# Moving the routing ranks of a decoder layer from the shared expert's columns to the first head of the mLSTM

## The chip, the cores and the metric

The kernel runs on one core of one Trainium2 chip. Times are microseconds (us) of device time for one launch. The engines are TensorE (PE in the profile, with its weight loads as PEld), VectorE (DVE), ScalarE (ACT), GpSimd (POOL) and SyncE (SP). Each has its own instruction stream, and they meet only at semaphores.

## The reference, cut to what matters

The layer has three parts, each added to its input and normalised: attention with 16 heads of 32, an mLSTM with 16 heads over a context, and a mixture of 16 experts (two per token) plus a shared expert. The part around the change is the routing of the third, and the heads of the second:

```python
x = _layernorm(x + attn(x))
x = _layernorm(x + mlstm(q=x, k=ctx, v=ctx))
x = _layernorm(x + ffn(x))

# mLSTM, for each of 16 heads
D = exp(log_D - max_log_D)                  # "decay" in the kernel
C = (q @ k.T / sqrt(dh)) * D                # "weighted"
h = (C / (max(|C.sum(-1)|, exp(-max_log_D)) + EPS)) @ v

# routing
logits = flat @ router_w.T
_, topk_idx = top_k(logits + router_bias, 2)
out = sum over e of combine[:, e] * ((silu(flat @ Wu[e]) * (flat @ Wg[e])) @ Wd[e])
out = out + (silu(flat @ Su) * (flat @ Sg)) @ Sd       # shared expert
```

To run an expert over its own tokens alone, the kernel gives each (token, choice) a place in that expert's list: the number of tokens so far that chose the expert, plus the token's rank among the 128 of its tile. Ranks and totals come from two small matmuls over the 0/1 matrix of choices, one against a triangular matrix and one against ones.

## The kernel before, in words

There are 16 sequences of 256 tokens. One pass of the first stage (a turn) works on three sequences at once, as a software pipeline: `b` is in attention, `y = b - 1` in the mLSTM, `w = b - 2` in the shared expert and the routing. The turns 2 to 14 are a hardware loop on each engine (on VectorE the loop is cut between `back` and `front`, so that the fronts of the turns 3 to 14 lie in it); the turns 0, 1, 15 and the two in which the pipeline empties are written out. In a loop the value that a wait wants is computed in a register, outside it is a constant. After the turns come the routed experts and the last normalisation, which the change leaves alone.

The order within a turn is written by hand, engine by engine. On TensorE: the projections of `b`, transposes, the router's logits, the gates of `y`, then the shared expert's four column blocks `ug(0)` to `ug(3)` (line 1149), the cumulated gates, and the 16 heads of `y`. For each head there is a `decay_mm` (lines 1194 and 1196), a `qk2_mm` (line 1215) and, after every second, an `av2` (lines 1232 and 1236). From head 4 to head 11 each head has two score matmuls `s_mm` of the attention beside it (line 1268). ScalarE turns a `decay_mm` into `decay` (lines 628 and 629). VectorE multiplies it with the head's scores: `weighted` (line 982). From here on w0, w1, ... name this instruction of head 0, 1, ... . In the heads 4 to 11 VectorE also takes two row maxima per head (`max_head`, line 872), and `s_mm` of score k waits for the maximum of score k - 2, since both use one PSUM bank.

The ranks of `w` are computed by `rank` on TensorE (lines 1124 and 1125), between `ug(1)` and `ug(2)`, into PSUM bank 0. VectorE copies them out in `read_ranks` (line 722) and adds them up in `place_own` (lines 736 to 740), ahead of `hidden(3)` (lines 843 and 848), which finishes `hT`, the shared expert's last hidden block. Then `place_chosen` (743, 744) stands behind w0, `place_gaps` (747 to 749) behind w1, `place_pairs` (754 to 758) behind w2 and `place_shares` behind w13. GpSimd scatters the finished pairs to DRAM. `qk2_mm` of head 0 writes bank 0 and so waits for `ranks_read`. `step(...)` issues an instruction and waits until it has finished.

```python
for c in range(1, SC):
    if y is not None and c == 2:
        rank(ranks_of_turn)
    ug(c)
```

Of the kernel before, what the change touches and what calls it, by code (L numbers as in the profile page):

```python
# [17 lines left out]
P = 128  # L18
B, S, D = 16, 256, 512
ST = S // P  # L20
# [9 lines left out]
E, TOPK, F = 16, 2, 256  # L30
FC = F // P
SF = TOPK * F
SC = SF // P
# [89 lines left out]
def attention_and_mlstm(nc, block, x, xT, ctx_in, ctxT, wqkv, wo, gate_w, gate_b, ln_scale, router_w, router_b,  # L123
# [3 lines left out]
    with ExitStack() as ctx:  # L127
# [46 lines left out]
        ones_k = sb("ones_k", [P, HD])  # L174
# [50 lines left out]
        before_sb = sb("before_sb", [P, P])  # L225
# [23 lines left out]
        gw_f = hT[:, 0:2, :].rearrange("p c (a n) -> p (c a) n", n=2 * GR)  # L249

        ps = ctx.enter_context(nc.psum_tensor("ps", [P, 8, 512], F32))
        ranks_of_turn = ps[:, 0, 0:2 * ST * E]


        first_in, late_in = sig("first_in", 12 * 16), sig("late_in", 7 * 16)
# [64 lines left out]

        FIRST_S, MAXIMA_AT = 4, 4 + H // 2
        FIRST_NUM, FIRST_HID = 10, 13
        PLACES_AT, GAP_AT, SHARES_AT = 0, 7, 13

        def scored_beside(h):
            return range(2 * (h - FIRST_S), 2 * (h - FIRST_S) + 2) if FIRST_S <= h < MAXIMA_AT else ()
# [340 lines left out]
        def _(dve):  # L667
# [19 lines left out]
            def turn_of(b, y, w):  # L687
# [28 lines left out]
                def over_e(v):  # L716
                    return v[:, :, :, :].rearrange("p k t e -> p (k t) e")

                def read_ranks(out):

                    wait(dve, ranks_ready, w, 1)
                    nc.vector.tensor_copy(ranks[:, :, :, :], out.rearrange("p (a t e) -> p a t e", a=2, e=E))\
                        .then_inc(ranks_read.sem, 1)
                    wait(dve, ranks_read, w, 1, rest=rest)

                def place_rows():

                    place_own()
                    place_chosen()
                    place_gaps()  # L730
                    place_pairs()

                step = Steps(dve, place_step, w) if w is not None else None
# [8 lines left out]
                def place_chosen():  # L742
                    step(nc.vector.tensor_tensor(by_k(onehot), by_k(onehot), over_k(place), ALU.mult), rest=rest)
                    step(nc.vector.tensor_reduce(picked[:, :, :].rearrange("p k t -> p (k t)"), over_e(scored), AX.X, ALU.add), rest=rest)

                def place_gaps():
                    step(nc.vector.tensor_reduce(pos_f[:, :, :].rearrange("p k t -> p (k t)"), over_e(onehot), AX.X, ALU.add), rest=rest)
                    step(nc.vector.tensor_tensor(best[:, :], picked[:, 0, :], picked[:, 1, :], ALU.max), rest=rest)
                    nc.vector.tensor_tensor(picked[:, :, :], picked[:, :, :],
                                            best[:, :].unsqueeze(1).to_broadcast([P, TOPK, ST]), ALU.subtract).then_inc(gap_done.sem, 1)  # L750
# [143 lines left out]
                def front():  # L894
# [30 lines left out]
                        nc.vector.tensor_tensor(chosen[:, :, :], onehot[:, 0, :, :], onehot[:, 1, :, :], ALU.add).then_inc(chosen_done.sem, 1)  # L925

                    if last:
                        read_ranks(ps[:, 0, 0:2 * ST * E])
                        place_rows()
                    if y is not None:  # L930
                        wait(dve, gates_ready, y, 1)
# [29 lines left out]
                    if y is not None:  # L961
# [4 lines left out]
                        nc.vector.scalar_tensor_tensor(gm_first, gm_hi[:, :].bitcast(F32), lo_sign[:, :], g_max, ALU.mult, ALU.subtract)  # L966
                        nc.vector.scalar_tensor_tensor(gm_rows[0:GR, 2, :], gm_hi[:, P:S].bitcast(F32), lo_sign[:, :], g_max[:, P:S],
                                                       ALU.mult, ALU.subtract).then_inc(g_rows.sem, 1)
                    if w is not None and y is not None:
                        read_ranks(ranks_of_turn)  # L970
                        place_own()
                    if w is not None:
                        hidden(3)
                    if last:
# [1 line left out]
                    if y is not None:  # L976
                        for h in range(H):
                            wait(dve, decay_done, y, h + 1)
                            wait(dve, qk2_ready, y, h + 1)
                            if h >= 4:  # L980
                                wait(dve, av2_pair, y, h // 2 - 1)
                            nc.vector.scalar_tensor_tensor(weighted[:, h % 4, :], ps[:, qk2_bank(h), 0:384], SCALE,  # L982
                                                           decay[:, h % 2, :], ALU.mult, ALU.mult).then_inc(weighted_done.sem, 1)
                            if w is not None and h == PLACES_AT:
                                place_chosen()
                            if w is not None and h == PLACES_AT + 1:
                                place_gaps()
                            if w is not None and h == PLACES_AT + 2:
                                place_pairs()
                            if w is not None and h == SHARES_AT:  # L990
                                place_shares()
                            if b is not None:
                                for k in scored_beside(h):
                                    max_head(k)
                                if h == MAXIMA_AT:
                                    maxima()
                        if b is None:
                            floors()
                            spread()
                    elif b is not None:  # L1000
                        for k in range(H):
                            max_head(k)
                        maxima()
# [74 lines left out]
        def _(pe):  # L1078
# [4 lines left out]
            def body(b, y, w, more):  # L1083
# [34 lines left out]
                                                   start=c == 0, stop=c == KC - 1)  # L1118
                    ins.then_inc(lg_ready.sem, 1)

                def rank(out):
                    wait(pe, chosen_done, w, 1)
                    flat = chosen[:, :, :].rearrange("p t e -> p (t e)")
                    nc.tensor.matmul(out[:, 0:ST * E], before_sb[:, :], flat, start=True, stop=True)
                    nc.tensor.matmul(out[:, ST * E:2 * ST * E], ones_k[:, 0:1].to_broadcast([P, P]), flat, start=True, stop=True)\
                        .then_inc(ranks_ready.sem, 1)

                def turn_qk():
# [44 lines left out]
                    turn_qk()  # L1173
                if w is not None:
                    if b is None and y is None:
                        rank(ps[:, 0, 0:2 * ST * E])
                    for c in range(1, SC):
                        if y is not None and c == 2:
                            rank(ranks_of_turn)
                        ug(c)  # L1180
                    if b is None and y is None:
                        pe.wait_ge(diag_done.sem, 3)
                        nc.tensor.matmul(ps[:, 1, 0:3 * P], ones_k[:, 0:1].to_broadcast([P, P]), sq_flat[:, 0:3 * P],
                                         start=True, stop=True).then_inc(across_ready.sem, 1)
# [14 lines left out]

                def qk2_mm(h):  # L1200
                    if h == 0:
                        if w is not None:
                            wait(pe, ranks_read, w, 1)
                        wait(pe, mq_in, y, 12 * 16)
                        wait(pe, mk_in, y, 12 * 16)
                        if b is not None:
                            wait(pe, rope_done, b, ST)
                        if b is not None:
                            wait(pe, qk_lo_done, b, 1)
                    elif qk2_bank(h) == qk2_bank(h - 1):  # L1210
                        wait(pe, weighted_done, y, h)
                    elif h >= 2:
                        wait(pe, weighted_done, y, h - 1)
                    for t, cols in ((0, slice(0, S)), (1, slice(S, 384))):
                        ins = nc.tensor.matmul(ps[:, qk2_bank(h), cols], mk_stack[:, h, P * t:P * t + P], mq_stack[:, h, P * t:S],  # L1215
                                               start=True, stop=True)
                    ins.then_inc(qk2_ready.sem, 1)
# [30 lines left out]
                def turn_den():  # L1248
                    wait(pe, denT_done, y, 1)
                    if b is not None:  # L1250
                        wait(pe, m_lo_done, b, 1)
                    for t in range(ST):
                        ins = nc.tensor.transpose(ps[:, 7, P * t:P * t + P], denT[:, P * t:P * t + P], id_sb[:, :])
                    ins.then_inc(den_ready.sem, 1)

                def s_mm(k):
                    if k == 0:
                        wait(pe, q_in, b, 12 * 16)
                        wait(pe, k_in, b, 12 * 16)
                        wait(pe, qk_lo_done, b, 2)  # L1260
                        if w is not None:
                            wait(pe, hT_done, w, SC)
                    if k == 0 and y is not None:
                        wait(pe, weighted_done, y, FIRST_S)
                    if k >= 2:
                        wait(pe, smax_done, b, k - 1)
                    for t in range(ST):
                        ins = nc.tensor.matmul(ps[:, 3 + 4 * (k % 2), S * t:S * t + S], q_stack[0:96, k, P * t:P * t + P],  # L1268
                                               k_stack[0:96, k // GQ, :], start=True, stop=True)
                    ins.then_inc(s_ready.sem, 1)  # L1270
# [7 lines left out]
                if y is not None:  # L1278
# [7 lines left out]
                    decay_mm(1)  # L1286
                    for h in range(H):
                        qk2_mm(h)
                        if b is not None:
                            for k in scored_beside(h):  # L1290
                                s_mm(k)
# [491 lines left out]
```

## Time and profile before

| | |
|---|---|
| median of 3 runs | 2021.1 us (2020.28 to 2021.53) |
| the profiled execution, its own time | 2021.1 us |
| its span, first to last instruction | 2019.4 us |
| TensorE busy | 1838.9 us, 91% of the span |
| VectorE busy | 1144.2 us, 57% |
| ScalarE busy | 645.9 us, 32% |
| GpSimd busy | 693.2 us, 34% |
| mean granted TensorE clock | 0.963 |

The span lies 1.7 us under the execution's own time. A timeline row reads: start in us from the span's start, duration in us, engine, line of the kernel, operation, output<-input, shapes, count, and in brackets how long the engine had been idle before it and which instruction ended that. Rows that stand side by side are merged under one count. A start minus the start before it is the pitch; back to back, an instruction's pitch is a little less than its duration.

### The profile page before, as it was taken

To read this page: it belongs to the slowest core of one execution; us is meant where nothing else is said; L and a number is where in the kernel's file an instruction comes from. 1 tells how busy PE (TensorE), PEld (TensorE's weight loads), DVE (VectorE), ACT (ScalarE), POOL (GpSimd) and SP (SyncE) were. 2 spreads that over 40 slices of the span, in tenths; PEclk is the share of its full clock that TensorE was granted. 3 is DMA by queue.
4 is the path that set the end of the run, shared out by engine and by line. 5 is a ranking of instruction groups with operands and counts; after the bars stand their busy time and mean duration, and the time that the engine had idled before them with its cause. 6 is when DMAs were issued, how large, how long until landed. Compare 5 with 4: busy or idle time off the path is not lost. (4 is left out here: it accounts for less than half of the span.)

```text
span 2019.4 us, 35489 instructions
## 1 busy us (share of the span) xinstructions
PE 1838.9 (91%) x11010; PEld 1178.5 (58%) x11011; DVE 1144.2 (57%) x2410; ACT 645.9 (32%) x1358; POOL 693.2 (34%) x754
## 2 busy tenths in 40 slices
PE   3879999999999999999999999998789999999990
PEld 1566675766757676675766657676444444444440
DVE  1467766767677677766767677676432222222225
ACT  0152433434234352433434233351312212211224
POOL 3024233343323424233343323322234444444440
PEclk8789999999999999999999999998899999999995
DMA  8154243443424344242443424332416577565549
GB/s 283 45 127 114 49 122 74 104 115 77 122 63 101 101 91 129 49 122 73 101 116 80 122 63 101 96 81 64 147 47 147 99 212 173 98 132 133 94 74 342
DMA packets 151787, 226.45 MB, mean 112 GB/s; under 512 B 32448, under 2 KB 107200, under 8 KB 149056
## 3 DMA queue, kind: packets, MB, share of 16 engines
q1 hardware_dynamic: 101616, 132.94, 24.9%
q0 software_dynamic: 38336, 92.38, 20.2%
q10 hardware_dynamic: 11792, 0.61, 0.4%
q8 instruction: 21, 0.34, 0.1%
q14 instruction: 22, 0.18, 0.0%
HBM read 94.70 MB, written 48.83 MB: 71 GB/s over the span
## 5 line engine op out<-in xcount | busy, mean ns | idle before, releaser
L1593 PE MATMUL ps<-ug_w,rowsT 128*128 x640 | 292.7, 601 | 8.0 <-SPq L1442 4.6
L482 POOL DMA_INDIRECT routed_ids<-pair_w,pos_w x64 | 64.0, 1001 | 452.1 <-DVE pair_w L768 407.7
L1593 PEld LDWEIGHTS ps<-ug_w,rowsT 128*128 128x128 f32 x640 | 122.9, 193 | 163.8 <-issue 163.8
L1482 POOL DMA_INDIRECT sum_rows<-y_sb,pairs x80 | 127.4, 1592 | 248.2 <-DVE y_sb L1560 119.1
L1087 PE MATMUL ps<-wqkv_sb,xT_sb 128*128 128x256 f32 (+1 forms) x512 | 172.1, 489 | 17.6 <-ACT maskr_sb L530 17.6
L890 DVE RECIPROCAL arden<-ps 128x256 f32<-128x256 f32 x64 | 112.5, 1758 | 113.2 <-PE ps L1337 103.4
L1548 DVE SCALAR_TENSOR_TENSOR silu<-tanh,ps 128x256 f32<-128x256 f32 x80 | 33.7, 421 | 251.8 <-ACT tanh L1503 251.8
L982 DVE SCALAR_TENSOR_TENSOR weighted<-ps,decay 128x384 f32<-128x384 f32 x256 | 140.1, 553 | 62.5 <-PE ps L1215 53.3
L872 DVE TENSOR_REDUCE smax<-ps 128x2 f32<-128x512 f32 x256 | 163.5, 679 | 15.2 <-PE ps L1268 15.2
L628 ACT ACTIVATE decay<-ps,g_col 128x256 f32<-128x256 f32 x256 | 121.6, 475 | 138.2 <-PE ps L1196 100.8
L1503 ACT ACTIVATE tanh<-ps 128x256 f32<-128x256 f32 x80 | 30.8, 385 | 375.4 <-PE ps L1593 375.4
L1612 PE MATMUL ps<-d_w,hidT 128*128 x320 | 150.5, 593 | 0.1
L1087 PEld LDWEIGHTS ps<-wqkv_sb,xT_sb 128*128 128x128 f32 x512 | 96.7, 191 | 91.7 <-issue 69.5
L649 ACT ACTIVATE probs<-ps 128x1024 f32<-128x1024 f32 x128 | 126.3, 1027 | 58.6 <-PE ps L1317 58.1
L1268 PE MATMUL ps<-k_stack,q_stack 96*128 96x256 f32 x512 | 113.9, 329 | 30.4 <-DMA q_stack<-qkT_lo 14.7
L545 ACT COPY hid_sq<-ps 128x320 f32<-128x320 f32 x32 | 13.6, 426 | 388.2 <-PE ps L1087 388.2
L1149 PE MATMUL ps<-x2T,su_sb 128*128 128x256 f32 x512 | 124.5, 386 | 1.9 <-DVE hT L848 1.7
L1149 PE MATMUL ps<-x2T,sg_sb 128*128 128x256 f32 x512 | 120.9, 379 | 0.0
L1373 PE MATMUL ps<-wo_sb,hid_sq 128*128 128x512 f32 x256 | 114.4, 600 | 5.5 <-DVE hid_sq L892 5.5
L495 POOL TENSOR_TENSOR hvar<-hvar,eps_half 128x32 f32<-128x32 f32 x16 | 87.5, 5466 | 84.3 <-DVE hvar L865 84.3
L1232 PE MATMUL ps<-weighted,ctx_sb 128*32 128x256 f32 (+1 forms) x1024 | 109.6, 335 | 5.9 <-issue 4.9
L1348 PE MATMUL ps<-sd_sb,hT 128*128 128x512 f32 x256 | 114.0, 598 | 0.7 <-DVE hT L848 0.7
(253 smaller groups left out, 3608.7 us busy)
## 6 DMA issues: line engine op xcount, KB each, us to landing
q_stack<-qkT_hi SPq DMA_DIRECT2D x128, 128.0 KB, 3.8
mk_stack<-ctxT_hi SPq DMA_DIRECT2D x128, 128.0 KB
mq_stack<-qkT_hi SPq DMA_DIRECT2D x128, 128.0 KB, 2.4
ug_w<-in_expert_ug SPq DMA_DIRECT2D x16, 1024.0 KB, 5.6
xT_sb<-in_xT SPq DMA_DIRECT2D x16, 512.0 KB, 3.4
x_sb<-in_x POOLq DMA_DIRECT2D x16, 512.0 KB, 3.8
ctxT_sb<-in_ctxT POOLq DMA_DIRECT2D x16, 512.0 KB, 3.9
q_stack<-qkT_lo SPq DMA_DIRECT2D x64, 128.0 KB, 4.9
```

The lines of the kernel that those rows point to most:

```text
L628: nc.scalar.activation(decay[:, h % 2, 0:S], ps[:, 1 + h % 2, 0:S], ACT.Exp, bias=g_col[:, 0, h:h + 1])
L649: nc.scalar.activation(probs[:, i % 4, :, :, :].rearrange("p j t s -> p (j t s)"), ps[:, 2 * (i % 2):2 * (i % 2) + 2, :].rearrange("p j n ...
L872: nc.vector.tensor_reduce(smax[:, k, :], ps[:, 3 + 4 * (k % 2), :].rearrange("p (t s) -> p t s", s=S), AX.X, ALU.max).then_inc(smax_done.s ...
L982: nc.vector.scalar_tensor_tensor(weighted[:, h % 4, :], ps[:, qk2_bank(h), 0:384], SCALE, decay[:, h % 2, :], ALU.mult, ALU.mult).then_inc ...
L1087: ins = nc.tensor.matmul(ps[:, 2 * t + lo // 512, 0:hi - lo], xT_sb[:, c, P * t:P * t + P], wqkv_sb[:, c, lo:hi], start=c == 0, stop=c == ...
L1149: ins = nc.tensor.matmul(ps[:, 6 + c % 2, lo:lo + S], wt[:, k, P * c:P * c + P], x2T[:, k, :], start=k == 0, stop=k == KC - 1)
L1268: ins = nc.tensor.matmul(ps[:, 3 + 4 * (k % 2), S * t:S * t + S], q_stack[0:96, k, P * t:P * t + P], k_stack[0:96, k // GQ, :], start=True ...
L1348: ins = nc.tensor.matmul(ps[:, 2 + t, :], hT[:, c, P * t:P * t + P], sd_sb[:, c, :], start=c == 0, stop=c == SC - 1)
L1373: ins = nc.tensor.matmul(ps[:, 6 + t, :], attT[:, c, P * t:P * t + P], wo_sb[:, c, :], start=c == 0, stop=c == KC - 1)
L1482: pool.indirect_dma_start(out=sum_dram, out_offset=bass.IndirectOffsetOnAxis(ap=tables.pairs[:, m, 0:1], axis=0), in_=y_sb[:, m % W, :], i ...
L1593: ins = nc.tensor.matmul(ps[:, 2 + k % 2, :], rowsT[:, k % 2, c, :], ug_w[:, bass.ds(slot, 1), c, :].rearrange("p o n -> p (o n)"), start= ...
L1612: ins = nc.tensor.matmul(ps[:, 4 + k % 2, :], hidT[:, k % 2, f, :], d_w[:, bass.ds(slot, 1), f, :].rearrange("p o d -> p (o d)"), start=f ...
```

## The change

`rank` is moved on TensorE from between `ug(1)` and `ug(2)` to right behind `qk2_mm(0)`, and writes bank 7 in place of bank 0. Bank 7 is where `ug(3)` has been, so `rank` gets a wait for the last `hT`. On VectorE `read_ranks` and `place_own` move from ahead of `hidden(3)` to behind w1; `place_chosen` and `place_gaps` become one and go behind w2; `place_pairs` goes behind w3. `qk2_mm(0)` loses its wait for `ranks_read`; `s_mm(1)` gets it (in the turn without attention `turn_den` does), as these write bank 7 next. The very last turn, which has the routing alone, keeps its order. It applies to 14 turns with all three sequences in work (2 to 15) and to the one with `y` and `w` alone.

```diff
-        PLACES_AT, GAP_AT, SHARES_AT = 0, 7, 13
+        RANKS_AT, PLACES_AT, GAP_AT, SHARES_AT = 1, 1, 7, 13
@@ VectorE, front
-                    if w is not None and y is not None:
-                        read_ranks(ranks_of_turn)
-                        place_own()
                     if w is not None:
                         hidden(3)
@@ VectorE, in the loop over the heads, behind weighted
+                            if w is not None and h == RANKS_AT:
+                                read_ranks(7)
                             if w is not None and h == PLACES_AT:
+                                place_own()
+                            if w is not None and h == PLACES_AT + 1:
                                 place_chosen()
-                            if w is not None and h == PLACES_AT + 1:
-                                place_gaps()
                             if w is not None and h == PLACES_AT + 2:
                                 place_pairs()
@@ TensorE
-                def rank(out):
+                def rank(bank):
                     wait(pe, chosen_done, w, 1)
+                    if bank == 7:
+                        wait(pe, hT_done, w, SC)
...
                     for c in range(1, SC):
-                        if y is not None and c == 2:
-                            rank(ranks_of_turn)
                         ug(c)
...
                     if h == 0:
-                        if w is not None:
-                            wait(pe, ranks_read, w, 1)
...
@@ s_mm
+                    if k == 1 and w is not None:
+                        wait(pe, ranks_read, w, 1)
...
                     for h in range(H):
                         qk2_mm(h)
+                        if w is not None and h == 0:
+                            rank(7)
```

TensorE in the loop's turn, before: the ranks (the two rows with `biased`) stand between the shared expert's second and third block.

```order
L1149 MATMUL ps<-x2T,sg_sb 128x256 x4
L1124 MATMUL ps<-biased,before_sb 128x32
L1125 MATMUL ps<-biased,ones_k 128x32
L73 ISA
L1149 MATMUL ps<-x2T,su_sb 128x256 x4
```

After: the same two rows (now lines 1121 and 1122) stand behind the scores of head 0 (line 1208, was 1215), ahead of the decay of head 2 (line 1189, was 1194).

```order
L1208 MATMUL ps<-mq_stack,mk_stack 128x256
L1208 MATMUL ps<-mq_stack,mk_stack 128x128
L73 REGISTER_ALU
L1121 MATMUL ps<-biased,before_sb 128x32
L1122 MATMUL ps<-biased,ones_k 128x32
L73 ISA
L1189 MATMUL ps<-gm_rows,head_sel 128x384
L1191 MATMUL ps<-maskr_sb,idr_sb 128x2x128
L1208 MATMUL ps<-mq_stack,mk_stack 128x256
```

So the decay of head 2 and the scores of head 1 now come two matmuls later.

VectorE in the loop's turn, before, from the copy of the ranks to w1:

```order
L722 COPY hid_sq<-ps 128x64
L736 TENSOR_TENSOR biased<-hid_sq,filled 128x16
L737 TENSOR_TENSOR filled<-filled,hid_sq 128x16
L738 TENSOR_TENSOR hid_sq<-onehot,logits 128x64
L739 TENSOR_TENSOR biased<-hid_sq,filled 128x16
L740 TENSOR_TENSOR filled<-filled,hid_sq 128x16
L73 REGISTER_ALU
L843 SCALAR_TENSOR_TENSOR gate_sb<-gate_sb,ps 128x256
L848 SCALAR_TENSOR_TENSOR hT<-gate_sb,ps 128x256
L73 REGISTER_ALU
L982 SCALAR_TENSOR_TENSOR weighted<-ps,decay 128x384
```

After, from w1 (line 975 is `weighted` now) to the instructions behind w2:

```order
L975 SCALAR_TENSOR_TENSOR weighted<-ps,decay 128x384
L721 COPY hid_sq<-ps 128x64
L734 TENSOR_TENSOR biased<-hid_sq,filled 128x16
L735 TENSOR_TENSOR filled<-filled,hid_sq 128x16
L736 TENSOR_TENSOR hid_sq<-onehot,logits 128x64
L737 TENSOR_TENSOR biased<-hid_sq,filled 128x16
L738 TENSOR_TENSOR filled<-filled,hid_sq 128x16
L73 REGISTER_ALU
L975 SCALAR_TENSOR_TENSOR weighted<-ps,decay 128x384
L741 TENSOR_TENSOR onehot<-onehot,biased 128x64
L742 TENSOR_REDUCE picked<-hid_sq 128x4
L743 TENSOR_REDUCE pos_f<-onehot 128x4
```

The six instructions of the copy and the sums stand between w1 and w2, where three small ones stood before.

## Rows read from the trace of the kernel before

**Rows 1.** Timeline of TensorE, around the ranks in the turn at 970 us.
```profile
971.75 1.89 PE L1149 MATMUL ps<-x2T,sg_sb 128*128 128x256 f32 x8
973.47 0.30 PE L1124 MATMUL ps<-biased,before_sb 128*128 128x32 f32 x2
...
974.02 1.99 PE L1149 MATMUL ps<-x2T,su_sb 128*128 128x256 f32 x8
```

**Rows 2.** Timeline of VectorE, the end of hidden(0) in that turn.
```profile
973.55 0.42 DVE L848 SCALAR_TENSOR_TENSOR hT<-gate_sb,ps 128x256 f32<-128x256 f32 x1
```

**Rows 3.** Timeline of VectorE, from the ranks' copy to w4, same turn.
```profile
980.34 0.20 DVE L722 COPY hid_sq<-ps 128x64 f32<-128x64 f32 x1
...
981.53 0.17 DVE L740 TENSOR_TENSOR filled<-filled,hid_sq 128x16 f32<-128x16 f32 x1
...
982.18 0.42 DVE L848 SCALAR_TENSOR_TENSOR hT<-gate_sb,ps 128x256 f32<-128x256 f32 x1
982.84 0.56 DVE L982 SCALAR_TENSOR_TENSOR weighted<-ps,decay 128x384 f32<-128x384 f32 x1 [0.24 <-ACT decay L629]
983.31 0.21 DVE L743 TENSOR_TENSOR onehot<-onehot,biased 128x64 f32<-128x64 f32 x1
983.63 0.22 DVE L744 TENSOR_REDUCE picked<-hid_sq 128x4 f32<-128x64 f32 x1
984.11 0.56 DVE L982 SCALAR_TENSOR_TENSOR weighted<-ps,decay 128x384 f32<-128x384 f32 x1 [0.26 <-DVE picked L744]
984.59 0.21 DVE L747 TENSOR_REDUCE pos_f<-onehot 128x4 f32<-128x64 f32 x1
...
985.34 0.56 DVE L982 SCALAR_TENSOR_TENSOR weighted<-ps,decay 128x384 f32<-128x384 f32 x1
...
986.41 0.56 DVE L982 SCALAR_TENSOR_TENSOR weighted<-ps,decay 128x384 f32<-128x384 f32 x1
987.36 0.56 DVE L982 SCALAR_TENSOR_TENSOR weighted<-ps,decay 128x384 f32<-128x384 f32 x1 [0.40 <-PE ps L1215]
```

**Rows 4.** Timeline of ScalarE, tanh of hidden(3), and decay of head 1.
```profile
981.23 0.39 ACT L552 ACTIVATE gate_sb<-ps 128x256 f32<-128x256 f32 x1 [3.07 <-PE ps L1149]
...
983.05 0.38 ACT L629 ACTIVATE decay<-ps,g_col 128x128 f32<-128x128 f32 x1
```

**Rows 5.** Timeline of TensorE, scores of head 0, decay 2, scores 1.
```profile
982.16 0.34 PE L1215 MATMUL ps<-mq_stack,mk_stack 96*128 96x256 f32 x2
982.86 0.44 PE L1194 MATMUL ps<-gm_rows,head_sel 128*128 128x384 f32 x1 [0.35 <-ACT decay L629]
...
983.26 0.35 PE L1215 MATMUL ps<-mq_stack,mk_stack 96*128 96x256 f32 x2
```

**Rows 6.** Timeline of TensorE and VectorE, score matmuls beside head 5, and w6.
```profile
988.57 1.10 PE L1268 MATMUL ps<-k_stack,q_stack 96*128 96x256 f32 x4 [0.15 <-DVE smax L872]
...
991.22 0.56 DVE L982 SCALAR_TENSOR_TENSOR weighted<-ps,decay 128x384 f32<-128x384 f32 x1 [0.45 <-PE ps L1215]
```

**Rows 7.** Timeline of TensorE, the ranks in the turn without attention.
```profile
1404.69 0.30 PE L1124 MATMUL ps<-biased,before_sb 128*128 128x32 f32 x2
...
1405.06 1.11 PE L1149 MATMUL ps<-x2T,su_sb 128*128 128x256 f32 x4
```

**Rows 8.** Timeline of the weight loads, ranks and decay 2, turn at 970.
```profile
973.26 0.41 PEld L1124 LDWEIGHTS ps<-biased,before_sb 128*128 128x128 f32 x2
...
982.86 0.18 PEld L1194 LDWEIGHTS ps<-gm_rows,head_sel 128*128 128x128 f32 x1 [0.50 <-ACT decay L629]
```

**Rows 9.** Timeline of VectorE, w0 and w4 in turn 2 (constant waits).
```profile
203.52 0.56 DVE L982 SCALAR_TENSOR_TENSOR weighted<-ps,decay 128x384 f32<-128x384 f32 x1 [0.31 <-ACT decay L629]
...
207.75 0.56 DVE L982 SCALAR_TENSOR_TENSOR weighted<-ps,decay 128x384 f32<-128x384 f32 x1 [0.82 <-PE ps L1215]
```

**Rows 10.** Busy time of each engine in a stretch of 2 us; PEclk 0.61.
```profile
1072.00:1074.00 2.00, 1.82 (x18) 0.89 (x18) 1.48 (x6) 1.17 (x4) 0.00 (x0) 0.61 0.00 0
```

**Rows 11.** Timeline of VectorE, w4 of the turn at 1057 us.
```profile
1075.03 0.56 DVE L982 SCALAR_TENSOR_TENSOR weighted<-ps,decay 128x384 f32<-128x384 f32 x1 [1.43 <-PE ps L1215]
```

More of the change, by code:

```diff
@@ L251, in attention_and_mlstm @@
         ps = ctx.enter_context(nc.psum_tensor("ps", [P, 8, 512], F32))
-        ranks_of_turn = ps[:, 0, 0:2 * ST * E]
         first_in, late_in = sig("first_in", 12 * 16), sig("late_in", 7 * 16)
@@ L717, in over_e, with read_ranks @@
                     return v[:, :, :, :].rearrange("p k t e -> p (k t) e")
-                def read_ranks(out):
+                def read_ranks(bank):
                     wait(dve, ranks_ready, w, 1)
-                    nc.vector.tensor_copy(ranks[:, :, :, :], out.rearrange("p (a t e) -> p a t e", a=2, e=E))\
+                    nc.vector.tensor_copy(ranks[:, :, :, :], ps[:, bank, 0:2 * ST * E].rearrange("p (a t e) -> p a t e", a=2, e=E))\
                         .then_inc(ranks_read.sem, 1)
@@ L744, in place_chosen @@
                     step(nc.vector.tensor_reduce(picked[:, :, :].rearrange("p k t -> p (k t)"), over_e(scored), AX.X, ALU.add), rest=rest)
-                def place_gaps():
                     step(nc.vector.tensor_reduce(pos_f[:, :, :].rearrange("p k t -> p (k t)"), over_e(onehot), AX.X, ALU.add), rest=rest)
@@ L927, in front @@
                     if last:
-                        read_ranks(ps[:, 0, 0:2 * ST * E])
+                        read_ranks(0)
                         place_rows()
@@ L983, in front @@
                                                            decay[:, h % 2, :], ALU.mult, ALU.mult).then_inc(weighted_done.sem, 1)
+                            if w is not None and h == RANKS_AT:
+                                read_ranks(7)
                             if w is not None and h == PLACES_AT:
+                                place_own()
+                            if w is not None and h == PLACES_AT + 1:
                                 place_chosen()
-                            if w is not None and h == PLACES_AT + 1:
-                                place_gaps()
                             if w is not None and h == PLACES_AT + 2:
@@ L1119, in route @@
                     ins.then_inc(lg_ready.sem, 1)
-                def rank(out):
+                def rank(bank):
                     wait(pe, chosen_done, w, 1)
+                    if bank == 7:
+                        wait(pe, hT_done, w, SC)
                     flat = chosen[:, :, :].rearrange("p t e -> p (t e)")
-                    nc.tensor.matmul(out[:, 0:ST * E], before_sb[:, :], flat, start=True, stop=True)
-                    nc.tensor.matmul(out[:, ST * E:2 * ST * E], ones_k[:, 0:1].to_broadcast([P, P]), flat, start=True, stop=True)\
+                    nc.tensor.matmul(ps[:, bank, 0:ST * E], before_sb[:, :], flat, start=True, stop=True)
+                    nc.tensor.matmul(ps[:, bank, ST * E:2 * ST * E], ones_k[:, 0:1].to_broadcast([P, P]), flat, start=True, stop=True)\
                         .then_inc(ranks_ready.sem, 1)
@@ L1175, in body @@
                     if b is None and y is None:
-                        rank(ps[:, 0, 0:2 * ST * E])
+                        rank(0)
                     for c in range(1, SC):
-                        if y is not None and c == 2:
-                            rank(ranks_of_turn)
                         ug(c)
@@ L1251, in turn_den @@
                         wait(pe, m_lo_done, b, 1)
+                    elif w is not None:
+                        wait(pe, ranks_read, w, 1)
                     for t in range(ST):
@@ L1264, in s_mm @@
                         wait(pe, weighted_done, y, FIRST_S)
+                    if k == 1 and w is not None:
+                        wait(pe, ranks_read, w, 1)
                     if k >= 2:
```

## The prediction

> **What bounds the kernel now.** I read the page first: TensorE is busy nine tenths of the span, so at first sight any matmul that stops waiting is worth its wait. The list of waits says next that TensorE loses little in the first stage, and that none of it is put down to the ranks. So I went to the timelines of the turn at 970 us, engine by engine, and asked at the ranks' old place and at their new one: what ended last?
>
> At the old place, [rows 1]: ug(1) hands over to the ranks at 973.47, and ug(2) starts at 974.02. ug(2) also waits for the first hidden block, which VectorE ends at 973.55 + 0.42 = 973.97 [rows 2]. Between 973.97 and 974.02 lies only the semaphore. How long the ranks themselves hold TensorE is seen where nothing else delays ug(2), in the turn without attention: 1405.06 - 1404.69 = 0.37 [rows 7]. In a normal turn they would be through at 973.47 + 0.37 = 973.84. So ug(2) is held by the hidden block and not by them: they run in a gap.
>
> At the old place of the sums on VectorE [rows 3]: the copy of the ranks starts at 980.34 and the last sum at 981.53. hidden(3) behind it needs ScalarE's tanh, which ends at 981.23 + 0.39 = 981.62 [rows 4]. VectorE would wait until 981.62 in any case: the six instructions lie in a gap too, and at most a tenth of a us sticks out. What follows, w0 at 982.84, waits for ScalarE's decay of head 0, not for hidden(3) (0.24 idle, ended by decay).
>
> At the new place it is different. From w0 to w4 VectorE has one short wait for ScalarE or TensorE, 0.40 ahead of w4 [rows 3]; otherwise w1, w2 and w3 come when VectorE is through with the small instructions between them. From w4 to w6 the engines hold each other: w4, two maxima, w5 on VectorE; then score 3 on TensorE, which waits for the second maximum; decay 7, av2, the scores of head 6; then w6. [rows 6] show both ends of it: the four matmuls at 988.57 take 1.10, with the wait for the maximum inside and 0.15 in front of them, and w6 comes 0.45 after VectorE went idle. From w4 to w6 it is 991.22 - 987.36 = 3.86. The idle 0.45 of VectorE is no slack: it is the part of the ring in which TensorE works. A late w4 makes the whole ring late, and what follows the ring is TensorE at its densest. So the question is by how much w4 moves.
>
> **The change part by part, per turn of the loop.**
>
> *ug(2), three small gains that are none.* Ranks gone from between the blocks: ug(2) still starts at 974.02. Bounds: 0 and a gain of 0.37; I take 0 from 973.97 against 973.84. Sums gone from ahead of hidden(3): 0 to 0.1, and w0 waits for decay anyway: 0. The wait of the first scores for ranks_read: the copy was over at 980.54, the scores start at 982.16 [rows 5]: 0.
>
> *Ranks behind the scores of head 0.* They now wait for the last hidden block, whose end is 982.18 + 0.42 = 982.60, perhaps 0.1 sooner without the sums. The scores of head 0 end at 982.50, so the wait itself costs little. Ranks from about 982.63 and 0.37 long: decay 2 starts at 983.00 where it started at 982.86, when ScalarE's decay 0 was ready. The scores of head 1 follow 0.40 behind decay 2 (983.26 - 982.86) and take 0.35: 983.75. w1 then starts at about 983.80; decay 1 is ready before, at 983.43 [rows 4]. Before, w1 was at 984.11, since place_chosen stood in front. So at w1 VectorE is 0.31 ahead.
>
> The Trainium skill, in "TensorE: Matmul & The Clock Gate", section "Step-by-step: what each phase is for", says that the weight load of a coming matmul is pulled ahead of the ones still running. By it the ranks' first loads would hide under the scores of head 0, as they did under ug(1), where the load began at 973.26, 0.21 before its matmul [rows 8]. But behind a wait this trace shows the load of decay 2 starting with its matmul, at 982.86, after 0.50 of idle [rows 8], and the moved ranks have a wait in front. By the rule w1 would come 0.2 sooner, and the total would be 2.4 us lower; I go by the row.
>
> *The copy and the sums behind w1.* w1 to the copy is one pitch of a weighted, 0.47 (983.31 - 982.84). The copy to the last sum is 981.53 - 980.34 = 1.19, and to the next weighted another 0.19, as the w behind a small last instruction and its register work needs that. w2 is at 983.80 + 0.47 + 1.19 + 0.19 = 985.65.
>
> *place_chosen with the gaps behind w2.* 0.47 to the first, 0.32 to the second (983.63 - 983.31), 0.32 again to the third, which waits in the same way, and 985.34 - 984.59 = 0.75 from it to w3: 1.86. w3 is at 987.51.
>
> *place_pairs behind w3.* As before behind w2: 986.41 - 985.34 = 1.07. w4 is at 988.58, against 987.36. ScalarE has decays 2 to 4 ready well before (each about 0.8 behind the weighted that frees its buffer), and the scores of head 4 are ready: VectorE alone sets w4 now. What was cover is gone: of the 1.28 to 1.38 moved in, 0.31 is won back at w1 and 0.40 was idle, but one dependent step and TensorE's ranks come on top. **Late by 988.58 - 987.36 = 1.22 us.**
>
> That is 12 turns (the fronts 3 to 14 of the loop): 14.6 us. In the three turns with constant waits (2, 15 and the one without attention), w0 to w4 takes 4.23 with 0.82 of it idle [rows 9], against 4.52 with 0.40 in the loop [rows 3]. Work there takes 3.41 / 4.12 = 0.83 of the loop's. The new stretch from w1 to w4 is 4.78 in the loop, so 3.97 there, plus 0.96 from w0 to w1: 4.93, late by 0.70. Three times: 2.1 us. The one saving of 0.37 in the turn without attention is smaller than what I can tell.
>
> Sum: 14.6 + 2.1 = 16.7 us. The profiled execution took 2021.1, which is the median of the runs too: **2037.8 us**, 0.8% slower.
>
> Bounds of the likeliest case. Low: the ranks' loads hide (0.2), the step behind the sums needs only 0.1, and pitches are 0.1 shorter: 0.85 a turn, 15 turns at most 13, at least 11: 2032. High: nothing of the 0.31 is won and the ranks' 0.37 comes in full: 1.22 + 0.31 + 0.2 = 1.7 a turn, 25: 2046.
>
> *The clock.* TensorE will idle over a us between the scores of head 4 and score 0, which waits for w3. The granted clock fell once in the stretch of the first heads, from full to the lower level of 1.2 GHz [rows 10], after short waits like the 0.35 of every turn [rows 5]; w4 then came with 1.43 of idle ahead in place of 0.40 [rows 11], so it cost 1.03. With emptier first heads this may come in more turns. Bounds: none, and all 12: 0 to 12 us. Since the turns have the same waits and it fell in one alone, I take none for the point and widen the upper end.
>
> **The rivals.**
>
> *The turn absorbs it.* VectorE idles 0.45 ahead of w6 [rows 6], and so again ahead of w8, w10 and w12; if that were slack, four times 0.45 would swallow 1.22, and the time would be 2021. For: the idle is there. Against: it is ended by TensorE's scores, whose matmuls wait for VectorE's maxima [rows 6]. Chance 0.11.
>
> *Faster.* The ranks leave TensorE's dense stretch. If ug(2) starts up to 0.37 sooner and that runs through to decay 0, 15 turns give 5.6 us, and w1 is 0.31 sooner besides: 2015. It decides at ug(2): the first hidden block must be ready before 973.84, and it is ready at 973.97; and the sums must not be what w2 waits for. Chance 0.11.
>
> *The clock falls in most turns.* As above plus 8 to 12 us: 2046 to 2050. For: one fall in the trace at this very place, and the longer idle. Against: the 13 other full turns have the same waits there and kept the clock. Chance 0.20.
>
> *The likeliest, w4 late by 0.85 to 1.7 and the clock as before:* 2032 to 2046, point 2038. Chance 0.58.
>
> **How the numbers follow.** 0.2% (4 us) is about what a measurement of this kernel can tell from no change. Slower by more: 0.58 + 0.20 = 0.78; within: 0.11, faster: 0.11. The range: from 2026, which takes in a part absorbed, to 2050 for the clock.
>
> **What would show it.** In the profile after: ug(2) starts as late behind ug(1) as now, with 0.5 of idle ended by hT. Pitch w1 to w2 about 1.85, w2 to w3 about 1.86, w3 to w4 about 1.07, with no idle ended by TensorE ahead of w4. w0 to w4 5.7 in place of 4.5. w4 to w6 still 3.86. TensorE waits for w3 ahead of score 0, over a us. The whole turn 1.2 longer. I am wrong if w4 to w12 has shrunk, if ug(2) is earlier, or if w2 comes less than 1.5 behind w1.

## The result, and the profile after

The changed kernel takes 2055.7 us (median of 4 runs, 2053.21 to 2058.03) against 2021.32. The ratio on record is 1.0156 with a 95% interval of 1.0137 to 1.0177; it compares means, and the mean of 14 executions of the changed kernel is 2054.2. The direction was forecast; the size was not. The loss is 34 us by the medians where 16.7 were summed up, and the time lies above the range, which ended at 2050. The two profiled executions, which all that follows is read from, are 31.9 us apart (2052.97 and 2021.1).

The page of the profile after, its span, busy times and granted clock:

```profile
span 2051.4 us, 35492 instructions
...
PE 1860.1 (91%) x11010; PEld 1192.4 (58%) x11011; DVE 1146.8 (56%) x2410; ACT 646.0 (31%) x1358; POOL 692.8 (34%) x754
...
PEclk8889999999999999999999999999889999999995
```

TensorE is busy for 21 us more with the same 11010 matmuls, and the mean granted clock of this execution is 0.952 where it was 0.963. So the loss has a second part beside waiting. The PEclk row shows none of it: its slices are 50 us wide, and a digit 9 stands for anything from 0.9 up.

VectorE after, in a turn in which the clock held; it answers to [rows 3]:

```profile
824.37 0.42 DVE L839 SCALAR_TENSOR_TENSOR gate_sb<-gate_sb,ps 128x256 f32<-128x256 f32 x1 [1.24 <-ACT gate_sb L551]
824.83 0.42 DVE L844 SCALAR_TENSOR_TENSOR hT<-gate_sb,ps 128x256 f32<-128x256 f32 x1
825.56 0.56 DVE L975 SCALAR_TENSOR_TENSOR weighted<-ps,decay 128x384 f32<-128x384 f32 x1 [0.31 <-ACT decay L628]
826.60 0.56 DVE L975 SCALAR_TENSOR_TENSOR weighted<-ps,decay 128x384 f32<-128x384 f32 x1 [0.48 <-PE ps L1208]
827.07 0.21 DVE L721 COPY hid_sq<-ps 128x64 f32<-128x64 f32 x1
...
828.36 0.56 DVE L975 SCALAR_TENSOR_TENSOR weighted<-ps,decay 128x384 f32<-128x384 f32 x1
...
830.24 0.56 DVE L975 SCALAR_TENSOR_TENSOR weighted<-ps,decay 128x384 f32<-128x384 f32 x1
...
831.33 0.56 DVE L975 SCALAR_TENSOR_TENSOR weighted<-ps,decay 128x384 f32<-128x384 f32 x1
...
835.19 0.56 DVE L975 SCALAR_TENSOR_TENSOR weighted<-ps,decay 128x384 f32<-128x384 f32 x1 [0.44 <-PE ps L1208]
```

From w0 (825.56) to w4 (831.33) it is now 5.77 where it was 4.52. Behind w1 (826.60) no weighted has idle time ahead of it until w6 (835.19), so VectorE alone sets the pace. w4 to w6 is 3.86, as before. And hidden(3), freed of the sums, simply waits 1.24 for its tanh: they had stood in a gap.

TensorE after, the same turn:

```profile
824.89 0.34 PE L1208 MATMUL ps<-mq_stack,mk_stack 96*128 96x256 f32 x2
825.30 0.41 PE L1121 MATMUL ps<-biased,before_sb 128*128 128x32 f32 x2
...
825.77 0.42 PE L1189 MATMUL ps<-gm_rows,head_sel 128*128 128x384 f32 x1
...
829.32 0.45 PE L1208 MATMUL ps<-mq_stack,mk_stack 96*128 96x256 f32 x2
830.95 0.71 PE L1265 MATMUL ps<-k_stack,q_stack 96*128 96x256 f32 x4 [1.19 <-DVE weighted L975]
```

The last row is new: 1.19 us in which TensorE waits for w3 ahead of score 0. At the old place of the ranks (the same turn, 10 us sooner) it now waits for the hidden block:

```profile
814.47 1.89 PE L1146 MATMUL ps<-x2T,sg_sb 128*128 128x256 f32 x8
816.74 0.48 PE L1146 MATMUL ps<-x2T,su_sb 128*128 128x256 f32 x1 [0.38 <-DVE hT L844]
```

From the block before to ug(2) it is 816.74 - 814.47 = 2.27, and it was 974.02 - 971.75 = 2.27 [rows 1]: the ranks are gone, and ug(2) starts no earlier.

The second part of the loss. Busy times in the turn at 467 us, first in the heads 0 to 3 and then in the heads 4 to 8; the columns are the stretch, its length, busy time and instructions of TensorE, its weight loads, VectorE, ScalarE and GpSimd, then the granted clock, the DMA share and GB/s:

```profile
466.00:472.00 6.00, 4.47 (x40) 3.34 (x39) 4.46 (x19) 3.46 (x11) 0.00 (x0) 1.00 0.05 8
472.00:483.00 11.00, 10.85 (x65) 8.01 (x66) 7.17 (x14) 3.69 (x11) 0.00 (x0) 0.57 0.00 0
```

and VectorE there:

```profile
472.37 0.56 DVE L975 SCALAR_TENSOR_TENSOR weighted<-ps,decay 128x384 f32<-128x384 f32 x1
...
477.66 0.56 DVE L975 SCALAR_TENSOR_TENSOR weighted<-ps,decay 128x384 f32<-128x384 f32 x1 [1.88 <-PE ps L1208]
```

In the first six us the clock is full and TensorE idles a quarter of the time; then it is granted 0.57 on the mean, mostly the lower level of 1.2 GHz, and the ring of w4 to w6 takes 477.66 - 472.37 = 5.29 in place of 3.86. In this turn w4 to w12 took 18.77 in place of 15.82. The clock fell so in 9 of the 12 turns of the loop whose fronts count; before it had fallen in one [rows 10, 11]. In all nine it fell 6.8 to 8.1 us behind w0, after the wait of 1.19. The price of a fall was 1.0 to 3.0 us: 1.99, 2.96, 1.02, 1.15, 2.14, 1.96, 2.95, 1.06 and 1.25, together 16.5.

The account, from w0 of turn 2 to w0 of the turn without attention: 1210.46 us before, 1242.92 after, 32.5 longer. Of that, w4 late: 12 times 1.25 and, in the turns 2 and 15, 0.68 and 0.62: 16.3. Falls of the clock: 16.5 less the 1.03 of the one before: 15.5. Together 31.8. The fall is no oddity of the profiled execution: over 14 executions of the changed kernel the mean granted clock of the whole was 0.950 to 0.955, against 0.962 to 0.964 in the executions of the kernel before. What sets the three turns that kept their clock apart from the nine is not shown.

### The profile page after: what moved, and what is told of

Read it like the earlier page. It is cut to its first block and busy times, and to the rows that moved or that the text cites. A ratio compares the mean times of both kernels' runs of the same rounds, so it can differ in the third digit from the quotient of the medians.

```text
span 2051.4 us, 35492 instructions
## 1 busy us (share of the span) xinstructions
PE 1860.1 (91%) x11010; PEld 1192.4 (58%) x11011; DVE 1146.8 (56%) x2410; ACT 646.0 (31%) x1358; POOL 692.8 (34%) x754
## 5 line engine op out<-in xcount | busy, mean ns | idle before, releaser
L1265 PE MATMUL ps<-k_stack,q_stack 96*128 96x256 f32 x512 | 121.2, 349 | 43.7 <-DVE weighted L975 15.2
L1265 PEld LDWEIGHTS ps<-k_stack,q_stack 96*128 96x128 f32 x512 | 84.8, 220 | 66.9 <-DVE smax L868 33.6
L1225 PE MATMUL ps<-weighted,ctx_sb 128*32 128x256 f32 (+1 forms) x1024 | 116.0, 350 | 5.9 <-issue 4.6
```

The lines of the kernel that those rows point to most:

```text
L1225: nc.tensor.matmul(ps[lo:lo + HD, 4 + i // 4, col + cols.start:col + cols.stop], ctx_sb[:, t, h, :], weighted[:, h % 4, part], start=t == ...
```

## The experiments

Two questions were left: is it VectorE's work between w0 and w4 that costs, or the ranks' place on TensorE? And do the falls come of the idle time it makes on TensorE? "Falls" counts the turns of the loop in which w0 to w4 or w4 to w12 was stretched by the lower clock. Each kernel was profiled once. Each ratio is against executions of the kernel before that were made beside that run, with medians of 2021.3, 2021.6 and 2021.2; the row "before" is one such set.

| kernel | us, median (range) | ratio to before, 95% | w0 to w4 | w4 to w12 | falls, of 12 |
|---|---|---|---|---|---|
| before | 2021.2 (2019.1 to 2026.2) | | 4.52 | 15.82 | 1 |
| changed | 2055.7 (2053.2 to 2058.0) | 1.0156 (1.0137 to 1.0177) | 5.77 | 15.8 to 18.8 | 9 |
| changed, 9 matmuls more | 2044.7 (2042.8 to 2048.4) | 1.0117 (1.0101 to 1.0133) | 5.77 | 16.13 | 0 |
| changed, 4 matmuls more | 2041.2 (2038.5 to 2043.5) | 1.0092 (1.0074 to 1.0110) | 5.77 | 15.82 | 0 |
| before, work behind w2 | 2045.7 (2045.0 to 2048.0) | 1.0123 (1.0108 to 1.0138) | 5.22 | 16.0 to 18.2 | 7 |
| before, work behind w3 | 2040.9 (2033.2 to 2042.6) | 1.0083 (1.0059 to 1.0107) | 5.23 | 15.8 to 18.0 | 8 |
| changed, pairs late | 2033.1 (2029.2 to 2037.1) | 1.0063 (1.0046 to 1.0081) | 4.53 | 16.10 | 0 |
| before, pairs late | 2030.0 (2026.4 to 2032.2) | 1.0042 (1.0029 to 1.0055) | 4.53 | 15.82 | 1 |
| chosen one later | 2020.9 (2019.0 to 2025.3) | 0.9996 (0.9987 to 1.0005) | 4.47 | 15.82 | 0 |
| pairs last | 2014.5 (2012.4 to 2015.4) | 0.9960 (0.9946 to 0.9975) | 4.12 | 15.83 | 0 |

The column "w0 to w4" is for turns in which the clock held there. The mean granted clock of all the executions bears the last column out: 0.950 to 0.955 for the changed kernel, 0.953 to 0.955 and 0.955 to 0.961 with the work behind w2 and behind w3, and 0.962 to 0.966 for every other row.

**Filling TensorE's idle time.** In the changed kernel, ahead of score 0 in the 14 full turns:

```diff
+                            if w is not None and h == FIRST_S:
+                                wait(pe, ranks_read, w, 1)
+                                for _ in range(9):       # 4 in the second
+                                    nc.tensor.matmul(ps[:, 7, 0:P], id_sb[:, :], id_sb[:, :], start=True, stop=True)
                             for k in scored_beside(h):
                                 s_mm(k)
```

Expected of nine:

> The changed kernel, and in the 14 full turns nine matmuls of 128x128 more on TensorE ahead of score 0, in the 1.19 us in which it waits there for w3. Their output is read by nobody. Nothing waits longer than before by the timeline. Theory (idle TensorE in the first heads lets the clock fall, and the fall stretches the ring of the heads 4 to 11): the falls there go from 9 turns to 0 to 2, w4 to w12 is 15.8 in all turns, w0 to w4 stays 5.77, and the time is 2021 + 17 = 2038. Rival (the falls come from the thin small matmuls of these heads, the ranks among them, or from chance, whether or not TensorE idles): falls in 7 or more turns, 2052 to 2058.

The falls went from 9 to 0, with the ranks, the small matmuls and every semaphore wait still in place, so the rival is out. But the time was 2044.7, not 2038: nine matmuls took 2.0 us and did not fit into the 1.19, so they held score 0 up themselves, by 0.3 in the loop and by 1.2 in the turns 2 and 15 (w4 to w12 17.0). Hence four:

> As the changed kernel with nine matmuls more ahead of score 0, but with four. The nine took 2.0 us where 1.19 was idle and delayed score 0 by themselves (w4 to w12 16.13 in place of 15.83); four should take 0.9 and end inside the idle time. Theory (the falls come of the idle time, and the rest of the loss is w4's lateness): no falls or one, turn 87.94 in all 12 turns of the loop as in the changed kernel's undisturbed turns, span 2036 to 2037, time 2038 to 2040. Rival (a fall needs only a little idle time, 0.3 is enough): falls in 3 or more turns, 2045.

TensorE with four of them (line 1292):

```profile
826.14 0.45 PE L1208 MATMUL ps<-mq_stack,mk_stack 96*128 96x256 f32 x2
826.42 1.10 PE L1292 MATMUL ps<-id_sb 128*128 128x128 f32 x8
827.77 0.71 PE L1265 MATMUL ps<-k_stack,q_stack 96*128 96x256 f32 x4 [0.24 <-DVE weighted L975]
```

The wait for w3 is still what releases score 0, but only 0.24 of it is idle. All twelve turns took 87.9 and none lost its clock, as in the changed kernel's undisturbed turns (87.94). The work to be done was more, and the kernel was 14 us faster. The median, 2041.2, is above my 2038 to 2040: the profiled span was 2042.0 where I had said 2036 to 2037. The surplus lies ahead of the turns in question: w0 of turn 1 came 3.9 later than before (121.36 against 117.43), and w4 to w12 of turn 1 took 18.2 in place of 16.7. Those first turns, part of them at the lower clock in every kernel, differ by some us from one kernel's profile to the next; why stays open.

**The same work without the change.** In the kernel before, ranks and sums at their old places:

```diff
+                            if w is not None and b is not None and h == 2:     # 3 in the second
+                                for q in range(2):
+                                    nc.vector.tensor_reduce(unused[:, q:q + 1], su_sb[:, 0, 0:512], AX.X, ALU.add)
```

> The kernel before, ranks and sums at their old places, and behind w2 two reductions of 128x512 more on VectorE (about 1.25 us, result read by nobody) in the 14 full turns. Theory (it is VectorE's work between w0 and w4 that counts, in lateness of w4 and in clock, not where the ranks stand): w3 1.25 late, w4 late by 1.25 - 0.40 = 0.85 in the loop's 12 turns, 0.4 in two, so 11 us, and clock falls in several turns for 5 to 15 us more: 2037 to 2047. Rival (the moved ranks on TensorE, with the wait for hT, make the falls): w4 late alone, 2032, falls in 0 to 2 turns.

The work behind w2 on VectorE (line 987), and then, in a fence of its own, what it does on TensorE ahead of score 0 (line 1272 here):

```profile
733.84 0.56 DVE L983 SCALAR_TENSOR_TENSOR weighted<-ps,decay 128x384 f32<-128x384 f32 x1
734.32 1.27 DVE L987 TENSOR_REDUCE unused<-su_sb 128x1 f32<-128x512 f32 x2
736.09 1.02 DVE L983 SCALAR_TENSOR_TENSOR weighted<-ps,decay 128x384 f32<-128x384 f32 x2
```

```profile
736.79 0.71 PE L1272 MATMUL ps<-k_stack,q_stack 96*128 96x256 f32 x4 [1.02 <-DVE weighted L983]
```

The same picture as in the changed kernel: TensorE idle 1.02 until w3 in the turns that reached it at the full clock, 7 falls, 2045.7 us. No rank has moved. w4 was late by 0.70, not 0.85, and score 0, held up by w3, added 0.3 to the next stretch.

> The kernel before with the same two reductions of 128x512 more on VectorE as in the run with extra work behind w2, but behind w3: w3 is on time, w4 late by 0.7 to 0.85 and TensorE gets scores 0 and 1 and decay 6 in between, and waits for w4 ahead of the scores of head 5 instead. Theory (the sum of VectorE's work between w0 and w4 sets the lateness, wherever it stands): turn longer by 0.7 to 0.9 without a fall. Falls: if any idle time of about a us does it, in several turns, 2040 or more; if only where it adds to the thin stretch of the first heads, fewer: 2031 to 2035.

w4 late by 0.71, as expected, wherever the work stands: the lateness is VectorE's sum. The falls were the open part, and they came, in 8 turns, though TensorE waited for w4 only 0.56 at a time here:

```profile
822.87 0.44 PE L1198 MATMUL ps<-gm_rows,head_sel 128*128 128x384 f32 x1 [0.38 <-ACT decay L630]
...
825.99 0.44 PE L1219 MATMUL ps<-mq_stack,mk_stack 96*128 96x256 f32 x2 [0.56 <-DVE weighted L983]
```

Not all of these falls can be the added work's. In two turns here the clock fell 2.9 us behind w0, right behind the wait of 0.38 and before the added work had begun. In the turn at 644 us it fell at 646.60, and the work (line 987) began at 647.74. Busy times there, columns as above, the granted clock third from the end:

```profile
646.00:647.00 1.00, 0.62 (x3) 0.36 (x2) 0.94 (x5) 0.50 (x3) 0.00 (x0) 0.80 0.00 0
647.00:648.00 1.00, 1.00 (x13) 0.45 (x16) 0.90 (x3) 0.67 (x3) 0.00 (x0) 0.50 0.00 0
```

With the work behind w2 there are two such turns as well, and the one fall of the kernel before is of this kind too (3.0 behind w0). So the added work accounts for 5 of the 7 falls and 6 of the 8.

Behind w3 these six came without any single wait of a us: 0.56 on top of the waits of 0.35 and 0.38 that were there did it. Here are the waits of TensorE of 0.1 us and more between the scores of head 0 and score 2, in a turn that kept its clock, and the falls of that kernel. Four matmuls more: 0.12 + 0.16 + 0.24 + 0.15 = 0.67, none. Changed, pairs late: 0.12 + 0.16 + 0.57 = 0.85, none. Before: 0.35 + 0.38 + 0.15 = 0.88, the one early fall. Behind w3: 0.35 + 0.38 + 0.56 + 0.15 = 1.44, six and two early ones. Changed: 0.12 + 0.16 + 1.19 + 0.15 = 1.62, nine. Behind w2: 0.35 + 0.38 + 1.02 = 1.75, five and two early ones. The kernels with more idle time here are the ones that lost their clock, but the number of falls does not grow with the sum among the last three, and this is no threshold of the chip.

The Trainium skill, in "TensorE: Matmul & The Clock Gate", section "What's actually happening", says the throttled state is the default and activity releases it. The filled kernels agree: matmuls more in the wait, no fall in any of the 12 turns where there had been 9, and the clock at its upper level.

**Taking work out between w0 and w4.** The same edit on both kernels: `place_gaps` behind w12, `place_pairs` behind w13, the shares behind w15, ScalarE's exponent behind decay 14.

```diff
-        RANKS_AT, PLACES_AT, GAP_AT, SHARES_AT = 1, 1, 7, 13
+        RANKS_AT, PLACES_AT, GAP_AT, SHARES_AT = 1, 1, 14, 15
...
-                            if w is not None and h == PLACES_AT + 2:
+                            if w is not None and h == 12:
+                                place_gaps()
+                            if w is not None and h == 13:
                                 place_pairs()
```

> The changed kernel, with the gaps (three instructions), the pairs (four) and the shares taken out of the heads 2 and 3 and put behind w12, w13 and w15, and ScalarE's exponent of the gap behind decay 14. Ranks and sums stay where the change put them. Theory: w0 to w4 becomes 1.04 + 1.76 + 1.27 + 0.48 = 4.55, as long as before, w4 is on time, TensorE idles some 0.3 ahead of score 0, the clock falls in 0 to 2 turns: 2020 to 2024. Rival (the ranks' new place costs by itself, by its wait or its matmuls): 2030 or more.

w0 to w4 fell from 5.77 to 4.53 with the ranks still at their new place, as summed up (4.55), and no turn lost its clock. So the ranks' place on TensorE does not make w4 late. The time, 2033.1 for 2020 to 2024, lies where the rival had it, but for another reason, two terms I had taken as free: w3 is late and followed by w4 at once, so the maxima wait 0.3 for score 0 (w4 to w12 16.10), and the late heads are not free for VectorE. w12 to w15 took 3.59 in place of 3.05. In the turns of the loop that is 0.84 a turn.

> The kernel before, with only the gaps, pairs and shares behind w12, w13 and w15, ScalarE's exponent behind decay 14. Theory: w2 0.75 sooner and w3 1.3 sooner, w4 then bound by ScalarE and TensorE at about 3.7 to 4.0 behind w0 in place of 4.53, so 0.5 to 0.8 us a turn: 2010 to 2014, with no clock fall. Rival (w4 is set by TensorE anyway, VectorE's 0.40 of idle says so): 2020 to 2022.

A miss, and the more useful one. VectorE was through early, w3 0.87 sooner, and w4 did not move: 4.53. In the path to w4 the rival holds, though not in the time: 2030.0, where the theory had 2010 to 2014 and the rival 2020 to 2022. The chain to w4 is then w1, which frees ScalarE's buffer for decay 3, then decay 5 on TensorE, av2, the scores of head 4:

```profile
812.82 0.45 PE L1194 MATMUL ps<-gm_rows,head_sel 128*128 128x384 f32 x1
...
814.88 0.45 PE L1194 MATMUL ps<-gm_rows,head_sel 128*128 128x384 f32 x1 [0.38 <-ACT decay L629]
...
816.17 0.45 PE L1215 MATMUL ps<-mq_stack,mk_stack 96*128 96x256 f32 x2
```

It begins at w1, and w1 had place_chosen in front of it, which this edit left there. And w12 to w15 again cost 0.54, which is the loss. "Changed, pairs late" differs from this kernel in the place of ranks and sums alone: w4 to w12 is 0.28 longer there in every turn of the loop, and the medians are 3.1 us apart, which the two intervals do not tell apart.

**Two orders built on that.** `place_chosen`, `place_gaps` and `place_pairs` one head later each, ranks and sums at their old places; and the same, but the pairs and shares behind w15:

```diff
-        PLACES_AT, GAP_AT, SHARES_AT = 0, 7, 13
+        PLACES_AT, GAP_AT, SHARES_AT = 1, 7, 13      # second: 1, 7, 15
...
-                            if w is not None and h == PLACES_AT + 2:
+                            if w is not None and h == SHARES_AT:      # second alone
                                 place_pairs()
```

> The kernel before with place_chosen, place_gaps and place_pairs each one head later (behind w1, w2, w3), ranks and sums at their old places: the one half of the change without the other. Theory: w1 comes at 0.83 behind w0 when scores 1 are there, w2 at 2.10, w3 at 3.33, w4 at 4.40 by VectorE in place of 4.53: 0.13 sooner a turn, 2019 to 2021. So the change's loss is all in the ranks' copy and sums, put behind w1. Rival (a later place_pairs costs by itself): 2025 or more.

w1 came 0.87 behind w0, w4 4.47, and the time is that of before. This is close to the change's other half alone (there the gaps stand behind w2 together with place_chosen), and it costs nothing.

> The kernel before with place_chosen behind w1, place_gaps behind w2, place_pairs and place_shares both behind w15, where VectorE then idles for 6 us. w4 hangs before on w1 by ScalarE's decay 3 and TensorE's decay 5 and av2, w1 comes 0.44 sooner, VectorE's work up to w4 needs 3.33 + 0.48 = 3.81 only. Theory: w4 at 4.1 behind w0 in place of 4.53, and the heads 12 to 15 no longer than before or 0.3 shorter: 0.4 to 0.7 us a turn, 2012 to 2016. Rival (the later pairs hold up GpSimd's scatter and its power of the variance): 2021 or more.

VectorE in it, w0 to w4 and behind w15:

```profile
720.13 0.56 DVE L982 SCALAR_TENSOR_TENSOR weighted<-ps,decay 128x384 f32<-128x384 f32 x1 [0.24 <-ACT decay L629]
721.00 0.56 DVE L982 SCALAR_TENSOR_TENSOR weighted<-ps,decay 128x384 f32<-128x384 f32 x1 [0.32 <-PE ps L1215]
...
723.51 0.56 DVE L982 SCALAR_TENSOR_TENSOR weighted<-ps,decay 128x384 f32<-128x384 f32 x1
724.25 0.56 DVE L982 SCALAR_TENSOR_TENSOR weighted<-ps,decay 128x384 f32<-128x384 f32 x1 [0.19 <-PE ps L1215]
...
743.34 0.16 DVE L754 CAST pos_w<-pos_f 128x4 int32<-128x4 f32 x1
```

w0 to w4 is 4.12, so with w1 0.40 sooner w4 is 0.40 sooner, as the chain from w1 says. w12 to w15 fell from 3.05 to 2.78, and no turn lost its clock: 2014.5 us, 0.4% faster than the kernel before (0.9946 to 0.9975), 2% faster than the changed one. GpSimd's power of the variance still waits for VectorE and not for the later scatter:

```profile
750.30 0.79 POOL L492 DMA_DIRECT2D ctx_sb<-in_ctx_in  x1
754.65 5.47 POOL L495 TENSOR_TENSOR hvar<-hvar,eps_half 128x32 f32<-128x32 f32 x1 [3.56 <-DVE hvar L865]
```

## Why the prediction was wrong, point by point

- **The step that failed is the term of the clock.** It was named, its place was right, and it was set to zero, "since the turns have the same waits and it fell in one alone". That reasons from the turns before, whose idle time the change itself was about to double: my own text says that TensorE would idle over a us more. The clock fell in 9 turns in place of 1, and that measured 15.5 us, almost half of the loss.
- **Its upper bound was low, too.** I priced a fall at 1.03, from the only one there was, in heads 2 to 4. In the ring of the heads 4 to 11 TensorE's matmuls are a part of every round, and a fall cost 1.0 to 3.0, 1.8 on the mean. 12 falls at that price would be 22 us and not 12. The rival "the clock falls in most turns" had the mechanism and a chance of 0.20; its 2046 to 2050 was short of the measured 2055.7 for this reason.
- **ug(2) gains nothing from the ranks' leaving: right.** 2.27 from the block before, as before. The idle time ahead of it, ended by hT, was to be 0.5 and is 0.38.
- **The sums ahead of hidden(3) stood in a gap: right.** It waits 1.24 for tanh now.
- **w1: 0.96 behind w0 forecast, 1.04 measured.** The ranks took 0.47 and not 0.37 (825.30 to 825.77).
- **w1 to w2 1.85, w2 to w3 1.86, w3 to w4 1.07 forecast; 1.76, 1.88 and 1.09 measured.** The lateness of w4 was to be 1.22 and is 1.25; that it is so near is partly luck, since w1 came 0.08 later and w1 to w2 was 0.09 shorter than forecast. With constant waits it was to be 0.70, and 0.60 to 0.68 was measured. The sum of this term, 16.7, is 16.3 in the two spans compared, which leave the turn without attention out (0.6 more).
- **The idle 0.44 of VectorE ahead of w6 is no slack: right.** w4 to w12 was 15.82 in every turn that kept its clock. The rival that the turn absorbs it is out.
- **Faster: out.** w1 did come 0.23 sooner against w0, and nothing followed from it.
- **The weight loads of the ranks.** By the sentence of the Trainium skill that the prediction cites they would have been hidden under the scores. They began with their own matmul, at 825.30, once hT was there; decay 2 came 0.47 behind that. That is in line with the row and not with the gain of 0.2.

## What to carry to other kernels

Where two engines pass work to each other head by head, ask of each small instruction what waits behind it on its own engine. Ahead of a wait for another engine it is free; inside a ring it costs its whole pitch, register work and semaphore included. And idle time made on TensorE can be paid twice, as here: once as lateness, and once in clock, in the stretch after it. When the trace shows even one fall of the granted clock at the place where a change adds idle time, put that term into the sum, priced by the TensorE share of the stretch that follows, and not by the turns that kept their clock.

## What the runs showed of the hardware that I had not expected

- The clock fell to 1.2 GHz in 7 to 9 of 12 turns of three kernels, though no wait of TensorE in the first heads was longer than 1.19 us; in one of the three the longest was 0.56. In the kernel before, with waits of 0.35, 0.38 and 0.15, it fell in 1.
- Four matmuls whose output nobody reads, in a place where TensorE would otherwise wait, took 9 falls to 0 and the kernel from 2055.7 to 2041.2 us.
- Once the clock is down it does not always come back in the dense stretch that follows: in two turns of the changed kernel it stayed low for 10 us with TensorE busy 10.85 of 11.
- A matmul of 128x128 by 128x128 in f32 behind its own weight load took 0.22 to 0.28 us here (nine in 2.0, four in 1.10): filler has to be sized from such a row.
